# A sparse attention stage whose products of probabilities and values are made turned round, four heads side by side in 32-partition groups

## The chip, the core and the metric

The kernel runs on one core of a Trainium2 chip. The metric is the time of one execution on the device, in microseconds (us). The core's engines work in parallel and wait for each other by semaphores: TensorE (PE in the profile; PEld is its weight load), VectorE (DVE), ScalarE (ACT), GpSimd (POOL), and SyncE (SP), which issues DMAs.

## The reference, cut to what matters

The reference chains a token layer, a windowed attention, two expert layers and a delta rule. The change is in the token layer alone. It is computed for B = 32 sequences of L = 512 tokens of D = 128 numbers, with 8 heads of 16:

```python
k_top = max(1, int(L * TOP_FRAC))            # 102 of 512
q, k, v = (split_heads(x @ w + b) for w, b in ...)   # B, 8, 512, 16
_, top_idx = jax.lax.top_k(jnp.sum(q * q, axis=-1), k_top)
q = q * mask[..., None]                      # mask: only the 102 top rows stay
probs = jax.nn.softmax(jnp.einsum('bhld,bhmd->bhlm', q, k) * scale, axis=-1)
attn = jnp.einsum('bhlm,bhmd->bhld', probs, v)
attn_out = attn @ o_w + o_b
h1 = _layernorm(x + attn_out, ln1_g, ln1_b)
ff = jax.nn.relu(h1 @ f1_w + f1_b) @ f2_w + f2_b
h2 = _layernorm(h1 + ff, ln2_g, ln2_b)
fused = h2 + attn_out
...                                          # convolution of width 3, relu, maximum over pairs of tokens
```

A row that is not among the 102 has q = 0 and gets the mean of the values, so only 102 rows per head need real attention.

## The kernel before

A first stage finds the 102 rows of each head. The stage of the change, `token_layer`, then works through the 32 sequences in a software pipeline. Its `all_turns` calls, on every engine, `turn(n, b, o, f)` for i = -1 to 33: n = i + 1 is the sequence whose keys and values are projected, b = i the one whose scores and probabilities are made, o = i - 1 the one whose attention output is placed, projected and normalised and goes up into the feed-forward layer, and f = i - 2 the one that comes down from it, is normalised again and convolved. The order of the work on each engine is the order in which its `turn` is written; semaphores alone tie the engines.

For sequence b, half a batch of heads at a time, TensorE makes the scores of four heads in four banks (`score`, L551, q and k being 32 rows per pair of heads, so four row groups of the array). VectorE takes the least (`least_score`, L858), ScalarE the exponential (`raise_scores`, L726), a tile of 102 x 512 per head. TensorE turns it into four blocks of 128 x 102 in one bank, `turned` (`turn_probs`, L559), ScalarE copies it to `probsT` (L733). Then `sum_values(b, m)` (L572) multiplies for head m: the weights are the 128 x 102 blocks of `probsT`, and 17 columns of `v1` stream past them, 16 of values and one of ones, whose sum is the denominator. The result, 102 x 17 per head, stands beside the others in the bank `sums`. VectorE divides (`divide`, L872 to L879), takes the mean off and splits the result into three bf16 parts (`split`, L885 to L891), and TensorE puts the rows at their places in 512 by products with 0/1 matrices (`place_outputs`, L585), which VectorE makes (`mark_place`, L834). The output is turned, projected, added to x (`add_x`, L902 and L906), normalised (statistics L811, L814; `inverse_root` L427, L430 and `gain_shift_1` L444, L447 on GpSimd; `normalize` L820 on VectorE), turned (`turn_h1`, L497), copied to `h1T` (L742), and goes through `up` (L612) into the four score banks, four `rectify` (two on ScalarE, L746, two on VectorE, L912) and, in the next turn, `down` (L623). `add_h1` (L919) adds it. GpSimd also issues the gathers of the queries of sequence b + 2 (`gather`, L418).

The banks `sums` are two, one for even and one for odd sequences, and hold, one after the other, the keys, the values, the head sums, the placed output, its transpose, the projection and `h1` turned. The waits at the head of each function keep that order:

```python
def project_keys(i):
    ...
    pe.wait_ge(o_scaled, i - 1)
def project_values(i):
    ...
    pe.wait_ge(ao_ready, i - 1)
def score(i, half):
    ...
    pe.wait_ge(ff_act, 2 * (i - 1))
    pe.wait_ge(ff_dve, 2 * (i - 1))
def divide(i):
    dve.wait_ge(o_done, H0 * (i + 1))
```

## Time and profile before

| | |
|---|---|
| runs | 4370.89, 4374.6, 4381.64 us (median 4374.6) |
| profiled execution, its own time | 4369.31 us |
| span of its records | 4367.5 us |
| mean granted clock of TensorE | 0.849 of full speed |
| token layer, full turns | from 233 to 1139 us of the span |
| TensorE, VectorE, ScalarE, GpSimd busy in the span | 76%, 59%, 36%, 49% |

Times in the rows are microseconds from the start of the span. The span is what lies between the first and the last record; the time of an execution is a little longer. A row of the timeline has the start, the length, the engine, the line of the kernel, the operation with output and inputs, and how many instructions were merged into it; in brackets stands how long the engine had been idle before it and what ended that.
### The profile page before, as it was taken

To read this page: it belongs to the slowest core of one execution; us is meant where nothing else is said; L and a number is where in the kernel's file an instruction comes from. 1 tells how busy PE (TensorE), PEld (TensorE's weight loads), DVE (VectorE), ACT (ScalarE), POOL (GpSimd) and SP (SyncE) were. 2 spreads that over 40 slices of the span, in tenths; PEclk is the share of its full clock that TensorE was granted. 3 is DMA by queue.
4 is the path that set the end of the run, shared out by engine and by line. 5 is a ranking of instruction groups with operands and counts; after the bars stand their busy time and mean duration, and the time that the engine had idled before them with its cause. 6 is when DMAs were issued, how large, how long until landed. Compare 5 with 4: busy or idle time off the path is not lost. (4 is left out here: it accounts for less than half of the span.)

```text
span 4367.5 us, 70461 instructions
## 1 busy us (share of the span) xinstructions
PE 3298.2 (76%) x23804; PEld 2599.8 (60%) x23804; DVE 2598.0 (59%) x7588; ACT 1593.4 (36%) x3152; POOL 2137.3 (49%) x2266
## 2 busy tenths in 40 slices
PE   5499999999969999999841257637777775999960
PEld 4377777777646666666631245436666664888860
DVE  5567676767546666666447961156776776355542
ACT  3144444444336566665510132212222221444430
POOL 0366666666344444444220017702466767766666
PEclk6599999999889999999955557769988887999985
DMA  5100000000072000000013014420001114666662
GB/s 155 35 20 18 23 18 22 18 22 18 4 313 84 1 1 1 1 1 1 1 39 87 0 35 88 83 74 1 15 30 34 36 34 116 212 208 204 203 189 58
DMA packets 230375, 273.12 MB, mean 63 GB/s; under 512 B 44138, under 2 KB 155626, under 8 KB 229994
## 3 DMA queue, kind: packets, MB, share of 16 engines
q1 hardware_dynamic: 184618, 206.62, 14.9%
q0 software_dynamic: 45440, 62.34, 6.5%
q8 instruction: 191, 3.13, 0.3%
q14 instruction: 126, 1.03, 0.1%
HBM read 129.17 MB, written 139.49 MB: 62 GB/s over the span
## 5 line engine op out<-in xcount | busy, mean ns | idle before, releaser
L2642 POOL DMA_INDIRECT pair_rows<-f_n,f_slots x384 | 379.1, 987 | 160.2 <-issue 108.8
L2654 POOL DMA_INDIRECT f_gath<-done_rows,f_slots x384 | 362.4, 944 | 173.7 <-issue 115.5
L1177 POOL TENSOR_TENSOR w_qk<-w_t 128x512 f32<-128x512 f32 x128 | 162.7, 1271 | 386.1 <-DVE w_t L1448 386.1
L418 POOL DMA_INDIRECT t_q_top<-q_rows,t_top_col x256 | 290.0, 1133 | 96.0 <-issue 70.8
L1470 DVE CUSTOM_DVE_ANT_0 w_masked<-w_bank,w_win_mask 128x128 f32<-128x128 f32 (+1 forms) x512 | 162.1, 354 | 222.1 <-PE w_bank L1269 222.1
L1373 ACT ACTIVATE w_probs<-w_masked,w_bias,w_root 128x128 f32<-128x128 f32 (+1 forms) x512 | 252.7, 542 | 74.3 <-DVE w_bias L1474 74.3
L572 PEld LDWEIGHTS t_sums<-t_v,t_probsT 128*102 128x102 f32 x2048 | 221.5, 178 | 42.7 <-issue 36.1
L733 ACT COPY t_probsT<-t_turned 128x408 f32<-128x408 f32 x256 | 126.9, 496 | 309.9 <-PE t_turned L559 309.9
L2732 PE MATMUL f_bank<-d_mid,d_inv 128*128 128x128 f32 x768 | 179.2, 332 | 70.0 <-ACT d_mid L2971 70.0
L572 PE MATMUL t_sums<-t_v,t_probsT 128*102 128x17 f32 x2048 | 222.0, 242 | 4.8 <-ACT t_probsT L733 4.3
L3394 DVE COPY f_hidT<-f_bank 64x512 f32<-64x512 f32 x160 | 109.2, 682 | 177.7 <-PE f_bank L2903 176.9
L1382 ACT COPY w_probsT<-w_bank 128x384 f32<-128x384 f32 x256 | 123.0, 480 | 250.6 <-PE w_bank L1278 250.6
L2725 PE MATMUL f_bank<-d_inv,d_g_low 128*128 128x128 f32 x768 | 130.0, 318 | 99.5 <-DVE d_inv L3140 70.8
L3140 DVE TENSOR_TENSOR d_inv<-d_inv,f_bank 128x512 f32<-128x512 f32 x160 | 105.7, 682 | 165.0 <-PE f_bank L2735 165.0
L1291 PE MATMUL w_bank<-w_v,w_probsT 128*128 128x65 f32 x1536 | 200.7, 267 | 0.0
L726 ACT ACTIVATE t_probs<-t_score,t_low 102x512 f32<-102x512 f32 x256 | 164.3, 689 | 83.3 <-DVE t_low L858 83.3
L1291 PEld LDWEIGHTS w_bank<-w_v,w_probsT 128*128 128x128 f32 x1536 | 192.4, 192 | 0.1
L2732 PEld LDWEIGHTS f_bank<-d_mid,d_inv 128*128 128x128 f32 x768 | 138.1, 231 | 90.3 <-ACT d_mid L2971 90.3
L1189 POOL TENSOR_TENSOR w_root<-w_root,w_half_neg 128x16 f32<-128x16 f32 x64 | 186.2, 2910 | 5.0
L2725 PEld LDWEIGHTS f_bank<-d_inv,d_g_low 128*128 128x128 f32 x768 | 111.0, 219 | 123.6 <-DVE d_inv L3140 91.4
L2911 PE MATMUL f_bank<-f_w,f_hidT 64*128 x1280 | 183.3, 284 | 0.8 <-DVE f_hidT L3394 0.8
L2892 PE MATMUL f_bank<-f_w,f_xgT 128*128 x1280 | 172.5, 279 | 0.0
(437 smaller groups left out, 9162.3 us busy)
## 6 DMA issues: line engine op xcount, KB each, us to landing
pair_rows<-w_zeros SPq DMA_DIRECT2D x80, 512.0 KB, 6.5
f_xg<-pair_rows SPq DMA_DIRECT2D x160, 256.0 KB
done_rows<-f_yg SPq DMA_DIRECT2D x160, 256.0 KB
q_xT<-in_xT SPq DMA_DIRECT2D x32, 256.0 KB, 2.8
q_rows<-q_q SPq DMA_DIRECT2D x32, 256.0 KB, 2.8
t_xT<-in_xT SPq DMA_DIRECT2D x32, 256.0 KB, 2.7
t_x<-in_x SPq DMA_DIRECT2D x32, 256.0 KB, 2.8
sum<-r_zeros SPq DMA_DIRECT2D x16, 512.0 KB, 6.0
```

Source lines behind the costliest of these rows:

```text
L418: pool.indirect_dma_start(out=q_top[u][0:TOP, h * HD0:(h + 1) * HD0], out_offset=None, in_=dram["q_rows"], in_offset=bass.IndirectOffsetOn ...
L572: ins = nc.tensor.matmul(sums_bank[u][0:TOP, h * (HD0 + 1):(h + 1) * (HD0 + 1)], probsT[:, m % 2, t, :], v1[u][:, t, h, :], start=(t == 0) ...
L726: nc.scalar.activation(probs[0:TOP, m, :], score_bank[m % HALF_HEADS][0:TOP, :], ACT.Exp, bias=low[i % 2][0:TOP, h:h + 1], scale=-1.0).the ...
L1189: nc.gpsimd.tensor_tensor(root[u][:, :, w, :], root[u][:, :, w, :], half_neg[:, 0:PT * H1].rearrange("p (t h) -> p t h", t=PT), ALU.pow)\
L1291: ins = nc.tensor.matmul(dst, probsT[u][:, h % 2, j * P:(j + 1) * P], v_sb[u][:, kt, h, :], start=(kt == 0), stop=(j != 1))
L1373: nc.scalar.activation(probs[u][:, h % 2, cols], masked[u][:, h % 2, cols], ACT.Exp, bias=bias[u][:, h, t:t + 1], scale=root[u][:, t, 0, h ...
L2642: pool.indirect_dma_start(out=keep.pair_rows[c], out_offset=bass.IndirectOffsetOnAxis(ap=slots[:, t * TOP_K + k:t * TOP_K + k + 1], axis=0 ...
L2654: pool.indirect_dma_start(out=gath[t % GATHERED][:, k, :], out_offset=None, in_=keep.done_rows[c], in_offset=bass.IndirectOffsetOnAxis(ap= ...
L2725: ins = nc.tensor.matmul(ps_mid(u)[:, t * P:(t + 1) * P], g_low[u][q][:, t, l - 1, :], inv[u][q][:, t, 0, :], start=True, stop=True)
L2732: ins = nc.tensor.matmul(ps_inv[u][:, lo:lo + P], inv[u][q][:, t, 1, :], mid[:, u, t, :], start=True, stop=True)
L2892: ins = nc.tensor.matmul(ps_13[:, j * 2 * I1:(j + 1) * 2 * I1], xgT[n % 2][:, j * P:(j + 1) * P], w13[:, :, :].rearrange("p e i -> p (e i) ...
L2911: ins = nc.tensor.matmul(ps_y[:, j * D:(j + 1) * D], hidT[n % 2][:, j * P:(j + 1) * P], w2[:, :, :].rearrange("p e d -> p (e d)")[:, bass. ...
```

## The change

The product of probabilities and values is turned round. The weights are now `v1` (128 x 32: 16 columns of values, one of ones, 15 of zeros, `v1` being widened for it), and the 102 columns of `probsT` stream; the output, 32 x 102, is a group of 32 partitions, and four heads go into the four groups of one bank. `sum_values` is called twice per sequence (half 0 and 1) instead of eight times, each time with 16 products. `probsT` now holds all eight heads. ScalarE copies the 128 x 204 result to `oT`, and TensorE turns it back in two transposes (`turn_sums`), in the next turn, behind `score(b, 0)`. `divide` on VectorE moves behind the four `least_score`. All four `rectify` are now on ScalarE, `up` is one piece, and `turn_queries` goes ahead of `turn_h1`.

```diff
@@ -278,14 +278,15 @@
-        v1 = two("v1", [P, LT, H0, HD0 + 1])
+        v1 = two("v1", [P, LT, H0, 2 * HD0])
...
-        probsT = sb("probsT", [P, 2, LT, TOP])
+        probsT = sb("probsT", [P, H0, LT, TOP])
+        oT = sb("oT", [P, 2, TOP])
@@ -389,16 +390,17 @@
+                    nc.gpsimd.memset(v1[u][:, :, :, HD0 + 1:], 0.0).then_inc(const, 1)
...
...
@@ -561,17 +562,28 @@
-                def sum_values(i, m):
-                    u, h = i % 2, HEADS[m]
-                    if m == 0:
+                def sum_values(i, half):
+                    u = i % 2
+                    if half == 0:
                         pe.wait_ge(v_ready, i + 1)
...
                             pe.wait_ge(h1T_ready, i - 1)
-                    pe.wait_ge(probsT_ready, H0 * i + m + 1)
+                    pe.wait_ge(probsT_ready, H0 * i + HALF_HEADS * (half + 1))
                     for t in range(LT):
-                        ins = nc.tensor.matmul(sums_bank[u][0:TOP, h * (HD0 + 1):(h + 1) * (HD0 + 1)],
-                                               probsT[:, m % 2, t, :], v1[u][:, t, h, :],
-                                               start=(t == 0), stop=(t == LT - 1))
+                        for j in range(HALF_HEADS):
+                            ins = nc.tensor.matmul(
+                                sums_bank[u][2 * HD0 * j:2 * HD0 * (j + 1), TOP * half:TOP * (half + 1)],
+                                v1[u][:, t, 2 * j + half, :], probsT[:, HALF_HEADS * half + j, t, :],
+                                start=(t == 0), stop=(t == LT - 1), skip_group_check=True)
+                            if t == LT - 1:
+                                ins.then_inc(oT_done, 1)
+
+                def turn_sums(i):
+                    pe.wait_ge(oT_ready, i + 1)
+                    for half in range(2):
+                        lo = 2 * TOP + P * half
+                        ins = nc.tensor.transpose(sums_bank[i % 2][0:TOP, lo:lo + P], oT[:, half, :],
+                                                  keep.ident[:, :])
                     ins.then_inc(o_done, 1)
@@ -606,15 +618,14 @@
-                def up(i, chunks):
+                def up(i):
                     pe.wait_ge(h1T_ready, i + 1)
-                    for c in chunks:
+                    for c in range(FC):
                         nc.tensor.matmul(score_bank[c][:, :], f1_w[:, c * P:(c + 1) * P], h1T[:, :],
...
                 def down(i):
-                    pe.wait_ge(ff_act, 2 * (i + 1))
-                    pe.wait_ge(ff_dve, 2 * (i + 1))
+                    pe.wait_ge(ff_ready, FC * (i + 1))
                     if i:
@@ -648,6 +659,8 @@
                         score(b, 0)
+                    if o is not None:
+                        turn_sums(o)
                     if f is not None:
@@ -655,53 +668,44 @@
                     if b is not None:
-                        sum_values(b, 0)
                         turn_probs(b, 1)
...
                     if b is not None:
-                        sum_values(b, 1)
                         score(b, 1)
...
                         mean_value(b)
-                        sum_values(b, 2)
                         turn_probs(b, 3)
...
                     if b is not None:
-                        sum_values(b, 3)
+                        sum_values(b, 0)
                         turn_probs(b, 4)
...
                     if b is not None:
-                        sum_values(b, 4)
                         turn_probs(b, 5)
...
                     if b is not None:
-                        sum_values(b, 5)
                         turn_probs(b, 6)
+                    if n is not None:
+                        turn_queries(n, b, f)
                     if o is not None:
                         turn_h1(o)
-                    if n is not None:
-                        turn_queries(n, b, f)
-                    if b is not None:
-                        sum_values(b, 6)
-                    if o is not None:
-                        up(o, (0, 1))
                     if b is not None:
...
                     if o is not None:
-                        up(o, (2, 3))
+                        up(o)
                     if f is not None:
...
                     if b is not None:
-                        sum_values(b, 7)
+                        sum_values(b, 1)
@@ -728,9 +732,9 @@
                     act.wait_ge(probs_turned, H0 * i + m + 1)
-                    if H0 * i + m >= 2:
-                        act.wait_ge(o_done, H0 * i + m - 1)
-                    nc.scalar.copy(probsT[:, m % 2, :, :].rearrange("p t r -> p (t r)"),
+                    if i:
+                        act.wait_ge(oT_done, H0 * (i - 1) + HALF_HEADS * (m // HALF_HEADS + 1))
+                    nc.scalar.copy(probsT[:, m, :, :].rearrange("p t r -> p (t r)"),
                                    turned_bank[:, 0:LT * TOP]).then_inc(probsT_ready, 1)
@@ -744,7 +748,12 @@
                     nc.scalar.activation(ff[:, c, :], score_bank[c][:, :], ACT.Relu,
-                                         bias=f1_b[:, c:c + 1]).then_inc(ff_act, 1)
+                                         bias=f1_b[:, c:c + 1]).then_inc(ff_ready, 1)
+
+                def copy_oT(i):
+                    act.wait_ge(oT_done, H0 * (i + 1))
+                    nc.scalar.copy(oT[:, :, :].rearrange("p g r -> p (g r)"),
+                                   sums_bank[i % 2][:, 0:2 * TOP]).then_inc(oT_ready, 1)
@@ -792,11 +801,13 @@
                         copy_h1T(o)
-                        rectify(o, 0)
                     if b is not None:
...
                     if o is not None:
-                        rectify(o, 2)
+                        for c in range(FC):
+                            rectify(o, c)
+                    if b is not None:
+                        copy_oT(b)
                     if f is not None:
@@ -859,7 +870,13 @@
-                    return sums_bank[i % 2][0:TOP, 0:H0 * (HD0 + 1)].rearrange("p (h c) -> p h c", h=H0)
+                    return sums_bank[i % 2][0:TOP, 2 * TOP:2 * TOP + 2 * P].rearrange(
+                        "p (g j c) -> p j g c", g=2, j=HALF_HEADS)
+
+                def by_side(ap):
+                    return ap.rearrange("p (j g) c -> p j g c", g=2)
+
+                inverse = o_scale[0:TOP, :].rearrange("p (j g) -> p j g", g=2)
@@ -868,11 +885,11 @@
                 def divide(i):
-                    dve.wait_ge(o_done, H0 * (i + 1))
-                    nc.vector.reciprocal(o_scale[0:TOP, :], sums_of(i)[:, :, HD0]).then_inc(inverse_ready, 1)
+                    dve.wait_ge(o_done, i + 1)
+                    nc.vector.reciprocal(inverse, sums_of(i)[:, :, :, HD0]).then_inc(inverse_ready, 1)
                     dve.wait_ge(inverse_ready, i + 1)
-                    nc.vector.tensor_tensor(top3, sums_of(i)[:, :, 0:HD0],
-                                            o_scale[0:TOP, :].unsqueeze(2).broadcast_to([TOP, H0, HD0]),
+                    nc.vector.tensor_tensor(by_side(top3), sums_of(i)[:, :, :, 0:HD0],
+                                            inverse.unsqueeze(3).broadcast_to([TOP, HALF_HEADS, 2, HD0]),
                                             ALU.mult).then_inc(o_scaled, 1)
@@ -907,11 +924,6 @@
-                def rectify(i, c):
-                    dve.wait_ge(ff_done, FC * i + c + 1)
-                    nc.vector.tensor_scalar(ff[:, c, :], score_bank[c][:, :], f1_b[:, c:c + 1], 0.0,
-                                            ALU.add, ALU.max).then_inc(ff_dve, 1)
-
                 def add_h1(i):
@@ -929,12 +941,11 @@
                 def turn(n, b, o, f):
-                    if o is not None:
-                        divide(o)
                     if b is not None:
...
                     if o is not None:
+                        divide(o)
                         split(o)
@@ -968,9 +979,6 @@
                         spread_queries(n)
-                    if o is not None:
-                        rectify(o, 1)
-                        rectify(o, 3)
```

On TensorE, from the last turn of probabilities but one to the start of `down` in the next turn, stood before:

```order
L559 MATMUL t_turned<-keep_ident,t_probs 128x102 x4
L497 MATMUL t_sums<-keep_ident,t_h 128x128 x4
L525 MATMUL t_mixed<-keep_ident,t_q_top 128x102
L572 MATMUL t_sums<-t_v,t_probsT 102x17 x4
L612 MATMUL t_score<-t_h1T,t_f_w 128x512 x2
L559 MATMUL t_turned<-keep_ident,t_probs 128x102 x4
L612 MATMUL t_score<-t_h1T,t_f_w 128x512 x2
L644 MATMUL t_mixed<-keep_ident,t_yT 128x128 x2
L572 MATMUL t_sums<-t_v,t_probsT 102x17 x4
L551 MATMUL t_score<-t_kT,t_q_diag 102x512 x4
L623 MATMUL t_mixed<-t_f_w,t_ff 128x128 x16
```

and now, at the same place (L574 is the new product, L585 the turning back of `oT`, L624 `up`):

```order
L560 MATMUL t_turned<-keep_ident,t_probs 128x102 x4
L527 MATMUL t_mixed<-keep_ident,t_q_top 128x102
L499 MATMUL t_sums<-keep_ident,t_h 128x128 x4
L560 MATMUL t_turned<-keep_ident,t_probs 128x102 x4
L624 MATMUL t_score<-t_h1T,t_f_w 128x512 x4
L655 MATMUL t_mixed<-keep_ident,t_yT 128x128 x2
L574 MATMUL t_sums<-t_probsT,t_v 32x102 x16
L552 MATMUL t_score<-t_kT,t_q_diag 102x512 x4
L585 MATMUL t_sums<-keep_ident,t_oT 102x128 x2
L634 MATMUL t_mixed<-t_f_w,t_ff 128x128 x16
```

The second turn of probabilities went ahead of `up`, the group of 16 products took the place of the last of the eight groups, and two transposes came between `score` and `down`.

On VectorE, at the start of a turn, stood before (L872 to L879 are `divide`, L858 `least_score`, L885 to L891 `split`):

```order
L912 TENSOR_SCALAR t_ff<-t_score,t_f_b 128x512 x2
L872 RECIPROCAL t_o_scale<-t_sums 102x8
L874 TENSOR_TENSOR t_o_top<-t_sums,t_o_scale 102x128
L879 TENSOR_TENSOR t_o_top<-t_o_top,t_v_mean 102x128
L858 TENSOR_REDUCE t_low<-t_score 102x1 x4
L885 CAST t_o_part<-t_o_top 102x128
L887 TENSOR_TENSOR t_o_rest<-t_o_top,t_o_part 102x128
L889 CAST t_o_part<-t_o_rest 102x128
L891 TENSOR_TENSOR t_o_part<-t_o_rest,t_o_part 102x128
L919 TENSOR_TENSOR t_z<-t_mixed,t_z 128x512
```

and now:

```order
L869 TENSOR_REDUCE t_low<-t_score 102x1 x4
L889 RECIPROCAL t_o_scale<-t_sums 102x8
L891 TENSOR_TENSOR t_o_top<-t_sums,t_o_scale 102x128
L896 TENSOR_TENSOR t_o_top<-t_o_top,t_v_mean 102x128
L902 CAST t_o_part<-t_o_top 102x128
L904 TENSOR_TENSOR t_o_rest<-t_o_top,t_o_part 102x128
L906 CAST t_o_part<-t_o_rest 102x128
L908 TENSOR_TENSOR t_o_part<-t_o_rest,t_o_part 102x128
L931 TENSOR_TENSOR t_z<-t_mixed,t_z 128x512
```

The two rectifiers are gone from here, and `divide` stands behind the four `least_score` instead of ahead of them.

## Rows read from the trace of the kernel before

**Rows 1.** The page: the span, and busy time of each engine.

```profile
span 4367.5 us, 70461 instructions
...
PE 3298.2 (76%) x23804; PEld 2599.8 (60%) x23804; DVE 2598.0 (59%) x7588; ACT 1593.4 (36%) x3152; POOL 2137.3 (49%) x2266
```

**Rows 2.** Windows of all engines: stretch, length, busy by engine, granted clock, DMA share.

```profile
607.75:638.48 30.73, 28.72 (x295) 22.54 (x295) 21.85 (x56) 13.54 (x25) 19.40 (x20) 1.00 0.10 20
233.29:1138.70 905.41, 867.88 (x8555) 676.88 (x8555) 632.58 (x1626) 392.21 (x725) 549.17 (x537) 0.96 0.09 19
684.90:688.30 3.40, 2.02 (x17) 1.81 (x17) 3.29 (x12) 1.92 (x4) 2.91 (x3) 0.95 0.31 84
688.30:695.10 6.80, 6.80 (x21) 4.13 (x20) 2.33 (x7) 0.50 (x1) 5.23 (x7) 0.53 0.16 42
```

**Rows 3.** Timeline of TensorE in one turn; the first row is of an early turn.

```profile
226.56 3.76 PE L612 MATMUL t_score<-t_h1T,t_f_w 128*128 128x512 f32 x4
...
607.75 1.12 PE L551 MATMUL t_score<-t_kT,t_q_diag 32*102 32x512 f32 x8
608.80 3.84 PE L623 MATMUL t_mixed<-t_f_w,t_ff 128*128 128x128 f32 x32
612.48 0.52 PE L559 MATMUL t_turned<-keep_ident,t_probs 102*128 102x102 f32 x4
...
625.77 1.13 PE L514 MATMUL t_sums<-t_v_w,t_xT 128*128 128x128 f32 x8 [1.38 <-DVE t_ao_shift L906]
626.73 0.81 PE L572 MATMUL t_sums<-t_v,t_probsT 128*102 128x17 f32 x8
627.39 0.55 PE L559 MATMUL t_turned<-keep_ident,t_probs 102*128 102x102 f32 x4
...
632.17 0.66 PE L497 MATMUL t_sums<-keep_ident,t_h 128*128 128x128 f32 x4 [0.59 <-POOL t_h L447]
...
633.50 1.98 PE L612 MATMUL t_score<-t_h1T,t_f_w 128*128 128x512 f32 x4
...
635.67 1.90 PE L612 MATMUL t_score<-t_h1T,t_f_w 128*128 128x512 f32 x4
637.41 0.38 PE L644 MATMUL t_mixed<-keep_ident,t_yT 128*128 128x128 f32 x2
637.63 0.81 PE L572 MATMUL t_sums<-t_v,t_probsT 128*102 128x17 f32 x8
638.51 1.12 PE L551 MATMUL t_score<-t_kT,t_q_diag 32*102 32x512 f32 x8
```

**Rows 4.** Timeline of VectorE in the same turn.

```profile
607.72 0.21 DVE L872 RECIPROCAL t_o_scale<-t_sums 102x8 f32<-102x8 f32 x1
...
608.29 0.29 DVE L879 TENSOR_TENSOR t_o_top<-t_o_top,t_v_mean 102x128 f32<-102x128 f32 x1
608.86 2.48 DVE L858 TENSOR_REDUCE t_low<-t_score 102x1 f32<-102x512 f32 x4 [0.28 <-PE t_score L551]
611.26 0.22 DVE L885 CAST t_o_part<-t_o_top 102x128 bf16<-102x128 f32 x1
...
612.68 0.69 DVE L919 TENSOR_TENSOR t_z<-t_mixed,t_z 128x512 f32<-128x512 f32 x1 [0.28 <-PE t_mixed L623]
...
637.62 0.75 DVE L912 TENSOR_SCALAR t_ff<-t_score,t_f_b 128x512 f32<-128x512 f32 x1 [1.34 <-PE t_score L612]
```

**Rows 5.** Timeline of GpSimd in the same turn.

```profile
617.28 1.27 POOL L459 TENSOR_TENSOR t_h<-t_h,t_ln_g 128x512 f32<-128x512 f32 x1 [1.30 <-DVE t_h L820]
...
626.83 0.21 POOL L427 TENSOR_TENSOR t_rstd<-t_mean_var,t_eps 128x4 f32<-128x4 f32 x1
...
629.47 1.30 POOL L444 TENSOR_TENSOR t_h<-t_h,t_ln_g 128x512 f32<-128x512 f32 x1 [1.31 <-DVE t_h L820]
```

**Rows 6.** The page's costliest groups: the copies of turned probabilities.

```profile
L733 ACT COPY t_probsT<-t_turned 128x408 f32<-128x408 f32 x256 | 126.9, 496 | 309.9 <-PE t_turned L559 309.9
```

**Rows 7.** Timeline of GpSimd at the start of the stage.

```profile
144.62 0.56 POOL L393 IOTA t_iota_i<- 128x512 int32 x1
```

More of the change, by code:

```diff
@@ L328, in token_layer @@
         scores_done = [sem(f"scores_done{j}") for j in range(4)]
-        low_ready, probs_ready, probs_turned, probsT_ready, o_done = map(
-            sem, ("low_ready", "probs_ready", "probs_turned", "probsT_ready", "o_done"))
+        low_ready, probs_ready, probs_turned, probsT_ready, oT_done, oT_ready, o_done = map(
+            sem, ("low_ready", "probs_ready", "probs_turned", "probsT_ready", "oT_done", "oT_ready", "o_done"))
         inverse_ready, o_scaled, o_centred, part0_ready, rest_ready, part1_ready, parts_ready = map(
@@ L356, in token_layer @@
         ALL_WEIGHTS = 16 * len(loads)
-        CONSTS = 9
+        CONSTS = 11
         HEADS = (0, 2, 4, 6, 1, 3, 5, 7)
@@ L395, in _ @@
                 nc.gpsimd.memset(head_mask[:, :], -(float(HD0) ** -0.5)).then_inc(const, 1)
-                pool.wait_ge(const, 7)
+                pool.wait_ge(const, 9)
                 nc.gpsimd.affine_select(out=head_mask[:, :], in_=head_mask[:, :], compare_op=ALU.is_ge,
@@ L400, in _ @@
                                         channel_multiplier=1).then_inc(const, 1)
-                pool.wait_ge(const, 8)
+                pool.wait_ge(const, 10)
                 nc.gpsimd.affine_select(out=head_mask[:, :], in_=head_mask[:, :], compare_op=ALU.is_ge,
@@ L544, in score @@
                         if i >= 2:
-                            pe.wait_ge(ff_act, 2 * (i - 1))
-                            pe.wait_ge(ff_dve, 2 * (i - 1))
+                            pe.wait_ge(ff_ready, FC * (i - 1))
                     else:
```

2 lines of the change are left out of this document (1 added, 1 removed).

## The prediction

> **What bounds the kernel now.** I read the page first: TensorE is busy 76% of a span of 4367.5 us [rows 1]. A share over the whole span says nothing of one stage, so I took the windows of the stage that is changed. In one full turn of its loop (607.75 to 638.48) TensorE is busy 28.72 of 30.73 us, VectorE 21.85, GpSimd 19.40, ScalarE 13.54 [rows 2]. It looks like a stage bound by TensorE, from which any removed matmul should come back as time. But what matters is which wait ends last, so I followed one turn in the timeline, engine by engine. I call T the start of `score(b, 0)`, 607.75; the next T is 638.51 [rows 3]: a turn is 30.76 us.
>
> TensorE waits only twice, and both waits name other engines: 1.38 us in front of `project_values` for VectorE's `ao_shift`, and 0.59 us in front of `turn_h1` for GpSimd's `h1` [rows 3]. So there is a chain through the other engines that is as long as TensorE's own work. It runs: the score matmuls release VectorE's four `least_score` at T + 1.11 (608.86); `split` follows at 611.26, `add_h1` at 612.68 after 0.28 us of waiting for `down` [rows 4]; then statistics and the second normalisation, which releases GpSimd at 617.28 for gain and shift, gathers and `shift_x`, one behind the other, until `inverse_root(o)` starts at 626.83 with no idle time noted before it; then the first normalisation, `gain_shift_1` at 629.47 [rows 5], `turn_h1` at 632.17, the copy `h1T`, `up` at 633.50 [rows 3]. `up` writes the four score banks, so the next `score` can't be before it. This closes the loop: T to `up` is 25.75 us through VectorE and GpSimd, `up` to the next T is 5.01 us on TensorE.
>
> **The change, part by part.** What TensorE does in a turn besides is only worth something where it stands on that loop.
>
> 1. Removed: eight groups `sum_values`, each 4 products in two passes of fp32. From 626.73 to the next group at 627.39 is 0.66 us for 8 passes, 0.083 us each [rows 3]. Eight groups are 5.3 us per turn. Only the last of them, m = 7, stands between `up` and the next T.
>
> 2. Added: two groups of 16 products, 32 passes each. The weights are now 32 columns of `v1` instead of 102 of `probsT`, and 102 columns stream instead of 17. Half of `up` streams 512 columns in four passes in 1.74 us (635.67 to 637.41) [rows 3], 0.435 each, so 102 columns take 0.087 us. The trace of before shows no product in column groups. The nearest row from below is `score`, whose four row groups together take 1.12 us for 8 passes of 512 columns [rows 3], where one after another would take 3.5 us: side by side they cost what one costs. The bound from above is one after another. Side by side a half is 8 x 0.087 = 0.70 us; one after another 32 x 0.087 = 2.78 us. I take the first, as it is the same machine with groups on the other side. Going into such groups costs something: from `sum_values` m = 7 to `score` is 0.88 us (637.63 to 638.51) for 8 passes worth 0.66, so 0.22 us of entry [rows 3]. After the change there are two entries behind `up`, one into the column groups and one into the row groups.
>
> 3. The piece from `up` to T: before 5.01. After: 2 x 1.74 for `up` (the turn of probabilities between the halves moves ahead of `up`, into the wait for `h1T`) + 0.22 for `turn_pooled` + 0.70 + 2 x 0.22 = 4.84 us. Gain 0.17.
>
> 4. Moved: `divide`. Before, it ran from 607.72 to 608.58, while TensorE did the scores, and cost nothing [rows 4]; its cover is gone, because the sums are turned back by `turn_sums` only after `score(b, 0)`, so VectorE takes the four `least_score` first and then `divide`, 0.86 us, and `split` behind it. Queued behind it are `add_h1`, the statistics and all that follows to `up`. It gives back the 0.28 us for which `add_h1` waited: net + 0.58 us. (`down` is later by `turn_sums`, two passes, 0.23 us from 32 in 3.68 for `down`, 608.80 to 612.48 [rows 3], still ahead of `add_h1`, which now starts 0.58 later.)
>
> 5. That shift is not absorbed on the way. The normalisation comes 0.58 later, GpSimd's row of work up to 626.83 follows it without a gap [rows 5], so `turn_h1` and `up` come 0.58 later.
>
> 6. Moved from VectorE to ScalarE: two rectifiers. VectorE was idle there (1.34 us before the second) [rows 4], so it gains nothing. On ScalarE the last one ends about 0.2 + 0.69 us behind `up`, at 4.4 of the 4.84 us: hidden; with a margin of 0.4 us. The copy `oT` (a copy of twice the columns takes 0.50 us [rows 6]) runs during `score`: hidden. The other waits that the change adds, on `probsT` of all heads, fall where TensorE has time.
>
> 7. Start and end: two memsets of 480 columns on GpSimd ahead of the first gathers, by the 512 columns of an iota in 0.56 us [rows 7], 1.1 us; at the end the copy and turning lie once on the path, about 0.8 us.
>
> Sum: + 0.58 - 0.17 = + 0.41 us per turn, times the 31 turns that have both a b and an o, 12.7 us, plus 1.9: + 14.6 us. Against the profiled execution, 4369.3 us, that is 4383.9; the median of the runs, 4374.6, lies 5.3 above it, so 4389. Of the 5.3 us that part 1 takes from TensorE, 16 x 0.087 + 2 x 0.22 + 0.23 = 2.1 go to the new work, and 3.2 become idle time.
>
> A rule speaks against part 2. First the rows: `down` has 128 columns of weights and 128 streaming, both near 0.11 us by the rate above, and comes to 0.115 us a pass [rows 3], so loading hides behind streaming when all rows are in use. The Trainium skill (TensorE: Matmul & The Clock Gate, "The mechanism") says a weight load overlaps a matmul in flight only where the row group differs; all four column groups use all rows. In its sentence on the background buffer it allows what the rows show, so the trace and the narrower rule disagree. By the rule the loads of 32 columns would be laid bare.
>
> **The clock.** One more thing moves. In the 3.40 us from 684.90 TensorE was busy 2.02 us, and from 688.30 to 695.10 the granted clock was 0.53, nearly all of it at the lower level of 1.2 GHz, where the matmuls took twice as long [rows 2]. Over the 29 turns from 233.29 to 1138.70 (905.41 us) [rows 2] this costs 905.41 - 29 x 30.76 = 13.4 us already. After the change the idle time in front of `project_values` grows from 1.38 to 1.38 + 0.58 + 4 x 0.66 - 1.14 - 0.23 = 3.2 us, and that in front of `turn_h1` from 0.59 to 0.59 + 2 x 0.66 = 1.9 us. So the clock will fall more often; but what it slows then is `project_values` and the convolution, with 1.9 us of slack behind them. A fall of 3.4 us at half pace costs 1.7 and is absorbed; one of 6.8 us, as in [rows 2], costs 3.4 and leaves 1.5. I take these to cost what they cost now, 13 us in all, between two ends: nothing (-13), or falls that reach `up`.
>
> **The rivals.**
> - *Faster: TensorE is what bounds, and the chain follows it.* Then the 3.2 us per turn of above come back: 31 x 3.2 = 100 us, 4275; half of it 4325. For it: TensorE 93% busy. Against: its two waits name VectorE and GpSimd. It decides if the work between T + 1.11 and `h1` can run ahead of the scores; I find nothing in it that can. 0.17.
> - *The clock falls cost nothing any more:* 14.6 - 13.4, 4376. TensorE's slack speaks for it. 0.13.
> - *The clock falls during `up`.* Passes of `up` at the lower level took 3.76 us where they take 1.98 [rows 3]. A fall of 3.4 us adds 1.7 us on the loop; in every turn 53 us, 4441; I'd expect some 4430. For it: only `turn_h1`, the queries and one turn of probabilities stand in the 3.2 us ahead of `up`. Against: in the turn shown they hold only two groups of products more, and `up` ran at full clock. 0.12.
> - *The column groups don't run side by side.* `up` to T becomes 3.48 + 0.22 + 2.78 + 0.44 = 6.92, + 2.49 us per turn, + 77 us, 4454. With only the loads laid bare, 32 x 0.083 x 32/102 = 0.83 us per half, + 1.24 per turn, + 38 us, 4415. 0.13 for both.
> - *Forecast:* the loop through VectorE and GpSimd stays the bound and grows by 0.4 us: 4370 to 4405, 0.45.
>
> **How the numbers follow.** A measurement of this kernel tells about 0.3%, 13 us, from no change. The forecast is just beyond that, so of its 0.45 I give 0.20 to the same and 0.25 to slower. With the rivals: faster 0.17; the same 0.20 + 0.13 = 0.33; slower 0.25 + 0.12 + 0.13 = 0.50. Predicted 4389. The range goes up to 4450, just short of groups one after another, and down to 4350, which leaves out most of the faster case.
>
> **What the profile after would show.** Turns of 31.2 us between full-clock starts; TensorE busy for some 25 us of each, waiting about 3 us for `ao_shift` and 1.9 us for `h1`; `divide` between `least_score` and `split`; from `up` to `score` 4.8 us; each group of 32 passes near 0.7 to 0.9 us; `inverse_root(o)` on GpSimd again without idle time before it. Wrong would be: a half of 2.8 us (groups one after another), `add_h1` not later than T + 5 (something else carried the chain), `up` taking over 4 us (clock), or a turn under 30 us, which would mean that the loop I followed was not the bound.

## The result, and the profile after

The changed kernel took 4347.8 us (median of 4 runs, 4344.1 to 4351.8), the kernel before on the same chip 4375.4 (4 runs, 4370.9 to 4381.6): ratio 0.9936, 95% interval 0.9919 to 0.9953. It is 28 us faster, where 4389 and "slower" were forecast; it lies 2 us below the range.

The page after, span and busy times (before: [rows 1]):

```profile
span 4342.4 us, 70555 instructions
...
PE 3176.4 (73%) x23867; PEld 2448.6 (56%) x23868; DVE 2554.8 (59%) x7524; ACT 1639.5 (38%) x3248; POOL 2138.7 (49%) x2268
```

One full turn and the 29 full turns after, in windows of all engines (before: the first two of [rows 2]):

```profile
594.21:625.20 30.99, 25.60 (x302) 18.43 (x298) 20.47 (x54) 14.84 (x28) 19.43 (x19) 1.00 0.09 20
218.90:1122.75 903.85, 775.29 (x8613) 555.19 (x8613) 592.18 (x1566) 432.47 (x811) 549.66 (x537) 0.96 0.09 19
```

TensorE lost 3.1 us of work per turn (28.72 to 25.60; 3.2 forecast) and the turn became longer, 30.76 to 30.99 us. The 29 turns together gave 1.3 us by the starts of their scores (the stretch in [rows 2] begins 0.2 us ahead of its score, which started at 233.52). The stage's middle is thus what the prediction said it would be: not bound by TensorE. TensorE's timeline of that turn:

```profile
609.08 0.91 PE L574 MATMUL t_sums<-t_probsT,t_v 128*32 128x102 f32 x32 [1.01 <-ACT t_probsT L737]
...
612.77 1.13 PE L516 MATMUL t_sums<-t_v_w,t_xT 128*128 128x128 f32 x8 [1.84 <-DVE t_ao_shift L923]
...
619.18 0.66 PE L499 MATMUL t_sums<-keep_ident,t_h 128*128 128x128 f32 x4 [1.17 <-POOL t_h L449]
...
620.51 3.70 PE L624 MATMUL t_score<-t_h1T,t_f_w 128*128 128x512 f32 x8 [0.32 <-ACT t_h1T L746]
624.05 0.38 PE L655 MATMUL t_mixed<-keep_ident,t_yT 128*128 128x128 f32 x2
624.36 0.91 PE L574 MATMUL t_sums<-t_probsT,t_v 128*32 128x102 f32 x32
625.20 1.12 PE L552 MATMUL t_score<-t_kT,t_q_diag 32*102 32x512 f32 x8
626.25 0.43 PE L585 MATMUL t_sums<-keep_ident,t_oT 128*102 128x128 f32 x2
```

and VectorE's behind the score (before: [rows 4]):

```profile
626.34 2.48 DVE L869 TENSOR_REDUCE t_low<-t_score 102x1 f32<-102x512 f32 x4 [7.92 <-PE t_score L552]
628.74 0.20 DVE L889 RECIPROCAL t_o_scale<-t_sums 102x8 f32<-102x8 f32 x1
...
629.62 0.23 DVE L902 CAST t_o_part<-t_o_top 102x128 bf16<-102x128 f32 x1
...
630.68 0.69 DVE L931 TENSOR_TENSOR t_z<-t_mixed,t_z 128x512 f32<-128x512 f32 x1
```

The reader sees the loop with T = 625.20: the four `least_score` at T + 1.14, `divide` 0.88 us with nothing before it, `add_h1` at T + 5.48 (before T + 4.93) without its wait. T to `up` is 26.30 us (594.21 to 620.51; before 25.75), `up` to T 4.69 (before 5.01): + 0.55 - 0.32 = + 0.23 us.

**Where the 25.1 us came from.** Between the two profiled executions (spans 4367.5 and 4342.4) I took the start of each `score(b, 0)` from TensorE's timeline. The table has the distances; "full turns" are the 29 from the third on, "clean" is the full turn that recurs without a low clock, "excess" is 29 x (mean - clean). The last of the 29 has no n and is some 1.5 us shorter than the others in nearly every kernel.

| kernel | products | first turn | second | clean | mean of full turns | excess |
|---|---|---|---|---|---|---|
| before | old | 26.98 | 35.74 | 30.76 | 31.21 | 13 |
| after | new | 17.45 | 31.13 | 30.99 | 31.17 | 5 |
| e1_one_group | new, one after another | 23.43 | 33.96 | 33.05 | 34.11 | 31 |
| e2_vector_longer | new | 18.19 | 32.07 | 31.60 | 32.12 | 15 |
| e3_tensor_longer | new | 17.34 | 31.05 | 30.98 | 31.18 | 6 |
| e4_order_alone | old | 25.68 | 36.88 | none | 35.21 | |
| e5_rest_alone | old | 31.56 | 38.68 | 30.44 | 31.31 | 25 |
| e6_sums_early | new | 18.62 | 31.27 | 30.42 | 30.62 | 6 |
| e7_before_warm | old | 31.55 | 37.75 | 30.76 | 31.47 | 21 |
| e8_after_warm | new | 17.68 | 31.27 | 30.99 | 31.17 | 5 |
| e9_bank_by_bank | new | 17.90 | 29.80 | 30.32 | 30.61 | 8 |
| e10_bank_warm | new | 18.73 | 30.57 | 30.33 | 30.62 | 9 |
| e11_before_filled | old | 21.85 | 36.88 | 30.76 | 31.72 | 28 |
| e12_after_filled | new | 18.64 | 30.39 | 30.99 | 31.17 | 5 |

From before to after: first turn - 9.5, second - 4.6, full turns - 1.3 (+ 6.7 by the clean turn, - 8 by the excess), from the last `score(b, 0)` to the first copy of the next stage on ScalarE 98.1 to 93.4, - 4.7, ahead of the first score - 0.5; that leaves 4.5 for the later stages, whose code is the same. Those two last differences prove little: in the profiles of kernels with before's products this way took 91.2 to 98.1 us, and the untouched later stages took 3123.4 to 3132.4 us in all profiles. The first two turns are what stands out, and the prediction had given start and end + 1.9 us. The windows of the first turn, before, then after:

```profile
170.80:197.78 26.98, 22.64 (x131) 17.08 (x131) 8.40 (x18) 9.65 (x18) 12.61 (x13) 0.63 0.11 23
```

```profile
170.32:187.77 17.45, 13.42 (x131) 8.28 (x131) 8.44 (x18) 9.55 (x18) 10.68 (x12) 0.77 0.16 35
```

VectorE has 8.4 us of work in it and TensorE 22.64, later 13.42. In the first turn there is no o and no f: none of the normalisations and GpSimd's steps that make the loop. What is left is TensorE with ScalarE's copies between, and the granted clock is at 0.63 and 0.77. The second turn was at 0.68 before and 0.78 after:

```profile
197.78:233.52 35.74, 30.76 (x252) 22.66 (x252) 16.63 (x43) 12.09 (x22) 16.61 (x16) 0.68 0.09 18
```

```profile
187.77:218.90 31.13, 24.31 (x257) 15.80 (x254) 15.84 (x40) 13.83 (x25) 18.51 (x18) 0.78 0.10 21
```

### The profile page after: what moved, and what is told of

It reads as the page before. It is cut to its first block and busy times, and to the rows that moved or that the text cites. A ratio compares the mean times of both kernels' runs of the same rounds, so it can differ in the third digit from the quotient of the medians.

```text
span 4342.4 us, 70555 instructions
## 1 busy us (share of the span) xinstructions
PE 3176.4 (73%) x23867; PEld 2448.6 (56%) x23868; DVE 2554.8 (59%) x7524; ACT 1639.5 (38%) x3248; POOL 2138.7 (49%) x2268
## 5 line engine op out<-in xcount | busy, mean ns | idle before, releaser
L869 DVE TENSOR_REDUCE t_low<-t_score 102x1 f32<-102x512 f32 x256 | 158.6, 680 | 255.5 <-PE t_score L552 255.5
L845 DVE TENSOR_SCALAR t_place<-t_iota_h,keep_top_f 102x512 bf16<-102x512 f16 x256 | 174.5, 713 | 0.0
```

Source lines behind the costliest of these rows:

```text
L845: nc.vector.tensor_scalar(place[i % 2][0:TOP, h, :], iota_h[0:TOP, :], top_f32[0:TOP, i, h:h + 1], None, ALU.is_equal).then_inc(place_read ...
```

## The experiments

Theory A, from the prediction: in the full turns the loop through VectorE and GpSimd is the bound, and TensorE's work counts only between `up` and T. Rival B: TensorE is what bounds, everywhere. The first six kernels test this and split the change; the other six go to the first turn and the best order.

**e1_one_group: the column groups.** All four heads of a half go into the same 32 partitions, so the heads overwrite each other.

```
-  sums_bank[u][2 * HD0 * j:2 * HD0 * (j + 1), ...],
+  sums_bank[u][0:2 * HD0, ...],
```

> The changed kernel, but the four heads of a half all write to the first group of 32 partitions, one over the other, so TensorE can't do them side by side; the output is not the reference's. In the changed kernel 32 passes take 0.84 us and a full turn 30.99 us. One after another they should take 32 x 0.087 = 2.8 us. Theory A (a full turn is the loop score, VectorE, GpSimd, h1, up, score): the first half lies in TensorE's idle time and costs nothing, the second lies between up and score, so + 1.9 us per turn, 32.9 us, and some 4 us more in the first turn: about 4348 + 63 = 4411 us. Theory B (TensorE's work sets the turn): both halves count, + 3.9 us per turn, about 4470 us.

4444.8 us, ratio 1.0172 (1.0143 to 1.0201). TensorE's timeline:

```profile
723.92 2.96 PE L574 MATMUL t_sums<-t_probsT,t_v 128*32 128x102 f32 x32 [1.01 <-ACT t_probsT L737]
726.81 0.57 PE L560 MATMUL t_turned<-keep_ident,t_probs 102*128 102x102 f32 x4
...
735.72 4.59 PE L624 MATMUL t_score<-t_h1T,t_f_w 128*128 128x512 f32 x8
740.15 0.38 PE L655 MATMUL t_mixed<-keep_ident,t_yT 128*128 128x128 f32 x2
```

A half takes 2.89 us (723.92 to 726.81) instead of 0.84: side by side is shown, and the forecast's upper bound of 2.78 for the other case was near. The clean turn grows by 2.06 us, 30.99 to 33.05, which is one half. But only 5 of the 29 turns were clean. In most of the others the clock was low in `turn_h1` and the start of `up`, 4.43 us from `up` to `turn_pooled` instead of 3.54. The expectation had the first and missed the second. The same happens in e4_order_alone below. The first turn grew from 17.45 to 23.43 us. Its halves took 2.89 and 4.46 us (the second at a low clock) instead of 0.84 each, 5.7 of the 6.0 us: there both halves count in full, as rival B has it.

**e2_vector_longer: work on the loop.** Three adds on VectorE between `divide` and `split`.

```
+  for r in range(3):
+      nc.vector.tensor_tensor(idle3[r], top3, top3, ALU.add)...
```

> The changed kernel with three more additions of 102 x 128 on VectorE between divide and split, about 0.29 us and a gap each, 0.9 to 1.0 us per turn, written to tiles that nobody reads. Theory A: they lie on the loop, so the full turn grows by the same 0.9 to 1.0, from 30.99 to 31.9 or 32.0 us, and the kernel by about 29 us, 4377. Theory B: VectorE is busy 59% and has 7.9 us of idle time in each turn, so nothing changes, 4348.

4381.6 us, ratio 1.0016 (1.0006 to 1.0026), 34 us above the changed kernel. VectorE's timeline has the adds with no wait behind them:

```profile
611.14 0.70 DVE L906 TENSOR_TENSOR t_idle<-t_o_top 102x128 f32<-102x128 f32 x3
611.75 0.22 DVE L907 CAST t_o_part<-t_o_top 102x128 bf16<-102x128 f32 x1
...
612.80 0.68 DVE L936 TENSOR_TENSOR t_z<-t_mixed,t_z 128x512 f32<-128x512 f32 x1
```

The adds took 0.61 us (611.14 to 611.75) where 0.9 to 1.0 were expected, and the clean turn went from 30.99 to 31.60, + 0.61: the piece behind the score is on the loop with its full length. The mean turn grew by more, 0.95; the other 0.34 us are low clock, of which this kernel has more (excess 15 us instead of 5): 12 of the 29 turns have a second fall of 3.4 us some 20 us behind T, and 7 have one of 6.8 us.

**e3_tensor_longer: work beside the loop.** Eight more transposes in `turn_fused`, ahead of the wait for `ao_shift`.

```
+  for r in range(2):
+      transpose(mixed_bank, h1[i % 2])
```

> The changed kernel with turn_fused done three times over, eight more transposes (about 0.9 us per turn) on TensorE, in front of project_values, where it is idle for 1.84 us. Theory A: nothing in the full turns, 30.99 us, and at most 1 or 2 us in all, 4348 to 4350; if anything, more activity there makes fewer falls of the clock. Theory B: + 0.9 us per turn, 4376.

4354.1 us, ratio 0.9956 (0.9938 to 0.9973). TensorE's timeline:

```profile
612.12 1.48 PE L499 MATMUL t_mixed<-keep_ident,t_h 128*128 128x128 f32 x12
614.57 1.13 PE L516 MATMUL t_sums<-t_v_w,t_xT 128*128 128x128 f32 x8 [0.98 <-DVE t_ao_shift L925]
```

The wait shrank from 1.84 to 0.98 us and the clean turn stayed at 30.98. A and not B, in the full turns. The 6 us above the changed kernel are not in the turns: its first, second and mean turns are the same to 0.1 us. They lie ahead of the first score, behind the last one and in the later stages, where the profiles scatter.

**e4_order_alone: what the order does.** The kernel before with its old products, in two groups of four heads at the places of the new ones.

```
-  def sum_values(i, m):
+  def sum_values(i, half):
...
+      for m in range(HALF_HEADS * half, HALF_HEADS * (half + 1)):
```

> The kernel before with the order of the change alone: probsT for all eight heads, and the products (old form, 102 columns of weights, 17 streaming) in two groups of four heads at the two places of the changed kernel; divide, rectifiers and up as before. Before: first turn 27.0 us from score to score, full turns 30.76. Theory A: three more heads' products, 3 x 0.66 = 2.0 us, stand behind up, so full turns of about 32.7 us, which lengthens the kernel by some 60 us, to about 4425; but the first turn gets shorter than before, about 21 us, since a turn of probabilities no longer waits behind the product of the head before: that would say that much of the gain at the start of the stage is the order. If instead the first turn stays at 25 us or more, that gain came from the passes saved.

4485.3 us, ratio 1.0252 (1.0233 to 1.0271). TensorE's timeline:

```profile
717.71 3.28 PE L614 MATMUL t_score<-t_h1T,t_f_w 128*128 128x512 f32 x4 [0.58 <-ACT t_h1T L737]
...
723.53 2.97 PE L574 MATMUL t_sums<-t_v,t_probsT 128*102 128x17 f32 x32
726.43 1.12 PE L551 MATMUL t_score<-t_kT,t_q_diag 32*102 32x512 f32 x8
```

Four heads' old products cost 2.90 us in one piece (723.53 to 726.43); behind `up` this stands wholly on the loop, and half of `up` took 3.07 us (717.71 to 720.78), low again. The full turns came to 35.2 us, not 32.7, and the kernel to 4485, not 4425: no turn was free of a low clock. At this place grouping doesn't pay with the old products. The first turn was 25.68 at a mean granted clock of 0.63, as before, so the order alone gives 1.3 us there; 21 were expected if the order were much of it.

**e5_rest_alone: the other moves.** The kernel before with four rectifiers on ScalarE, `up` in one piece, `turn_queries` and the last turn of probabilities ahead.

```
-  up(o, (0, 1))
...
-  up(o, (2, 3))
...
+  turn_probs(b, 7)
+  up(o, (0, 1, 2, 3))
```

> The kernel before with the small edits alone: all four rectifiers on ScalarE, up in one piece, the last turn of probabilities ahead of up, queries ahead of turn_h1; the products stay as they were, a head at a time. Theory A: the 0.35 us of the turn of probabilities leave the piece between up and score, but 0.1 to 0.3 of it come back, because the product and the turn together are longer than the wait for h1T: full turns of 30.5 to 30.7 us instead of 30.76, and 2 to 8 us less in all, 4368 to 4373; the first turn stays at 27 us. Theory C (the gain of the change comes from these edits): 4350.

4371.3 us, ratio 0.9986 (0.9977 to 0.9995). The clean turn is 0.32 us shorter, 30.44, but the excess is 25 us instead of 13 and the first turn 31.56. The median is 6 us below before's on the same chip (2 to 10 by the interval), so the moves alone give at most a part of the 28 us.

**e6_sums_early: an order after theory A.** If only the loop counts, the second half of the products and the turning of the sums belong ahead of `up` and T, and `divide` back in front of `least_score`. The last turn of probabilities goes ahead of `turn_h1`, and ScalarE copies `oT` ahead of its rectifiers.

```
   turn_h1(o)
...
+  sum_values(b, 1)
...
   up(o)
+  turn_sums(b)
...
   turn_pooled(f)
-  sum_values(b, 1)
...
```

> The changed kernel rearranged: the last turn of probabilities and the second group of products stand ahead of up (in the wait for h1 and its copy), oT is copied ahead of the rectifiers, turn_sums comes right behind up in the same turn, and divide is ahead of least_score again. Theory A: the 0.58 us of divide leave the loop and the piece from up to score shrinks from 4.69 to about 4.45 (then the last rectifier holds it), so full turns of about 30.2 us instead of 30.99: 24 us less, 4324. Theory B: TensorE does the same work, no change, 4348.

4330.5 us, ratio 0.9893 (0.9878 to 0.9908), faster than both; 4324 was expected. TensorE's timeline, then VectorE's:

```profile
615.12 0.91 PE L574 MATMUL t_sums<-t_probsT,t_v 128*32 128x102 f32 x32
615.96 3.70 PE L624 MATMUL t_score<-t_h1T,t_f_w 128*128 128x512 f32 x8
619.50 0.38 PE L585 MATMUL t_sums<-keep_ident,t_oT 128*102 128x128 f32 x2
619.72 0.38 PE L655 MATMUL t_mixed<-keep_ident,t_yT 128*128 128x128 f32 x2
620.53 1.12 PE L552 MATMUL t_score<-t_kT,t_q_diag 32*102 32x512 f32 x8 [0.43 <-ACT t_ff L750]
```

```profile
619.92 0.21 DVE L888 RECIPROCAL t_o_scale<-t_sums 102x8 f32<-102x8 f32 x1 [5.39 <-PE t_sums L585]
...
621.64 2.48 DVE L868 TENSOR_REDUCE t_low<-t_score 102x1 f32<-102x512 f32 x4 [0.86 <-PE t_score L552]
...
625.45 0.69 DVE L930 TENSOR_TENSOR t_z<-t_mixed,t_z 128x512 f32<-128x512 f32 x1 [0.28 <-PE t_mixed L634]
```

`divide` lies in idle time again and `add_h1` is at T + 4.92, with the 0.28 us of waiting that it had before. The clean turn is 30.42. `up` to T is 4.57: a new wait of 0.43 us for the last rectifier took most of what the products had left.

**e9_bank_by_bank: that wait.** e6_sums_early with each bank's rectifier waited for by itself.

```
-  if i >= 2:
-      pe.wait_ge(ff_ready, FC * (i - 1))
...
+  if half == 0 and i >= 2:
+      pe.wait_ge(ff_ready, FC * (i - 2) + j + 1)
   nc.tensor.matmul(score_bank[j][0:TOP, :], ...
```

> The order of e6_sums_early (products and turning of the sums ahead of the score), and score(b, 0) waits for the rectifier of each bank by itself, not for all four. In e6_sums_early score(b, 0) starts 0.43 us late for the last rectifier. If the loop runs through the start of the score to VectorE's four least_score, one behind the other, which theory A says, then only the first bank's start matters and the turn falls from 30.41 by 0.3 to 0.4 us to about 30.05; 31 turns are 9 to 12 us: 4318 to 4322 us, ratio 0.986 to 0.987. Rival: the four matmuls count by the last of them, or the turn is held by another wait of the same length (down, whose last rectifier comes no earlier, then add_h1): no gain, 4330 us, ratio 0.9893.

4329.1 us, ratio 0.9903 (0.9887 to 0.9920): no gain. TensorE's timeline, then a row of VectorE's:

```profile
616.24 1.51 PE L552 MATMUL t_score<-t_kT,t_q_diag 32*102 32x512 f32 x8
617.68 3.84 PE L634 MATMUL t_mixed<-t_f_w,t_ff 128*128 128x128 f32 x32
```

```profile
621.55 0.69 DVE L930 TENSOR_TENSOR t_z<-t_mixed,t_z 128x512 f32<-128x512 f32 x1 [0.65 <-PE t_mixed L634]
```

The score starts 4.07 us behind `up` (612.17), 0.5 us earlier, but takes 1.44 instead of 1.05 until `down`, and `add_h1` waits 0.65 us for `down`: T + 5.31. The clean turn gained 0.10 us, not 0.35. The rival of the expectation was right: TensorE's `score` and `down` in a row are now as long as VectorE's way.

**The first turn: e7_before_warm and e8_after_warm.** Both kernels with work on TensorE in the wait ahead of the first score.

```
+  if i == 0 and half == 0:
+      for c in range(FC):
+          nc.tensor.matmul(score_bank[c][:, :], f1_w[:, c * P:(c + 1) * P], f1_w[:, :], ...)
```

> The kernel before, with four matmuls of 512 columns (those of up's shape, of weights, into the still unused score banks) put on TensorE in the 8.85 us in which it waits for the first q_diag. They cost 3.5 us at the upper and 7.4 us at the lower level of the clock, so they are over when q_diag comes, and their results are overwritten. What is at issue is the 9.5 us by which the changed kernel's first turn (17.45 us from score to score, against 26.98) is shorter, and the 4.6 us of its second. Theory C (clock): TensorE runs at the lower level until the middle of the first turn, and the changed kernel only comes out of it earlier. Then busy work ahead of the first score brings the clock up before it; before's first turn falls from 26.98 to about 20 us, its second from 35.74 to about 31, and the kernel is 7 to 12 us faster than before, ratio 0.997 to 0.998. Theory W (work): the first turn is short because eight groups of products became two; then before's first turn stays within 2 us of 26.98, ratio 1.000.

> The changed kernel with the same four matmuls ahead of its first score. Theory C: its first turn, which is at the lower level until the second score, falls from 17.45 to about 14 to 15 us, so that the difference between the two warmed kernels is 4 to 6 us in the first turn, where it is 9.5 unwarmed, and near nothing in the second, where it is 4.6. Median 4343 to 4347 us. Theory W: the difference in the first turn stays near 9.5 us.

Neither came: 4377.5 us, ratio 1.0009 (0.9999 to 1.0018), and 4348.6, ratio 0.9945 (0.9929 to 0.9962). In e7_before_warm the extra matmuls were over after 4.3 us, 5.1 us of waiting followed (4.2 and 5.6 in e8_after_warm), and the score ran at the lower level. The window of the first turn in e7_before_warm:

```profile
170.11:201.66 31.55, 27.30 (x131) 21.37 (x132) 8.40 (x18) 9.66 (x18) 12.62 (x13) 0.50 0.10 20
```

The granted clock was 0.50 from end to end and the turn took 31.55 us, with the same instructions that took 26.98 in the kernel before. So the clock moves this turn by several us, but this pair doesn't say how much of the 9.5 is clock.

**e11_before_filled and e12_after_filled.** More of it: eight matmuls ahead, and six fills of four transposes in the waits of turn 0.

```
+  if i == 0 and m in (0, 1, 2, 4, 5, 6):
+      for t in range(4):
+          nc.tensor.transpose(mixed_bank[:, t * P:t * P + TOP], keep.ident[0:TOP, :], ...)
```

> The kernel before, with TensorE kept at work in its first turn: eight matmuls of 512 columns ahead of the first score (7 of the 8.85 us of waiting at the upper level of the clock), and four turns of the identity into the unused mixed_bank behind six of the eight turn_probs of turn 0, where TensorE waits 0.59 us for the copy. In e7_before_warm, with four matmuls and 5.1 us of waiting behind them, the clock had risen and was at the lower level again when the score came, and the whole first turn ran there, in 31.55 us. What is at issue is how much of the first turn's difference (26.98 against 17.45) is work and how much is clock. From rows: at the upper level a head takes 1.88 us in before (turn of its probabilities, copy, products, from one turn to the next) and 1.22 in the changed kernel, which pays 0.91 for each half: 8 x 0.66 - 2 x 0.91 = 3.5 us by the work. Theory C: if the clock holds, before's first turn is 19 to 20 us, 7 to 8 less than 26.98, with no instruction of its own changed, and the kernel is 7 to 12 us faster than before, ratio 0.997 to 0.998. Theory W: it stays at 25 to 27. If the clock falls all the same, the first turn is about 31.5 and nothing is decided on the size.

> The changed kernel with the same eight matmuls and the same six fills. Theory C: the part ahead of 177.15, which ran at the lower level, goes at the upper: first turn 15 to 16 us instead of 17.45, so that with both clocks up the two kernels' first turns differ by the 3.5 to 4.5 us of the work. Median 4345 to 4348. Theory W: the difference stays at 9.5 us.

4366.6 us, ratio 0.9985 (0.9975 to 0.9995), and 4345.7, ratio 0.9933 (0.9917 to 0.9950). The window of the first turn in e11_before_filled:

```profile
171.09:192.94 21.85, 18.09 (x156) 14.51 (x155) 8.37 (x18) 9.57 (x18) 11.54 (x12) 0.93 0.12 29
```

With the clock at 0.93 the old products' first turn took 21.85 us, though TensorE had more to do: 5.1 us less than before, and the median was 6 us lower. That part is clock; 19 to 20 us had been expected. The other 4.4 us to the 17.45 of the changed kernel go with the products; by the work alone, from one turn of probabilities to the next at the upper level, the rows give 1.88 us a head before (186.53 to 188.41) and 1.22 after (184.58 to 185.80), 8 x 0.66 less 2 x 0.91, 3.5 us. In e12_after_filled the clock was at 0.53 from 175 to 180 all the same and the turn took 18.64, not 15 to 16, with its own fills in it; so the changed kernel's first turn with the clock up throughout was not seen, and the split is good to a us or two.

**e10_bank_warm.** e9_bank_by_bank with the matmuls ahead.

> e9_bank_by_bank with the four matmuls of e7_before_warm and e8_after_warm ahead of the first score. By theory C it is another 2 to 5 us faster than e9_bank_by_bank, 4315 to 4318 us; by theory W the same as e9_bank_by_bank.

4327.2 us, ratio 0.9896 (0.9880 to 0.9913); its first turn, 18.73, didn't gain. e6_sums_early, e9_bank_by_bank and e10_bank_warm can't be told apart; all beat both kernels.

## Why the prediction was wrong

**Parts 1 and 2, removed and added work: right.** TensorE's work fell by 3.1 us per turn, 3.2 forecast. A half took 0.84 us (624.36 to 625.20); 0.92 with its entry was forecast. A load and its matmul took 0.026 us (0.84 / 32) side by side, and 0.090 us (2.89 / 32) one after another in e1_one_group, where the streaming alone was put at 0.087. Whoever had gone by the narrower rule of the Trainium skill (TensorE: Matmul & The Clock Gate, "The mechanism"), which lets a load overlap only where the row group differs, would have had 32 bare loads per half. The trace doesn't show them.

**Parts 3 to 5, the loop: right, a little mis-sized.** T to `up` became 26.30 us, forecast 25.75 + 0.58 = 26.33. `up` to T became 4.69, forecast 4.84: `up` took 3.54, not 3.48, but `turn_pooled` with the entry behind it 0.31, not 0.44, and the half with its entry 0.84, not 0.92. So the clean turn is + 0.23, not + 0.41, and 29 turns + 6.7, not + 11.9. e2_vector_longer (0.61 us put on the loop, + 0.61) and e3_tensor_longer (nothing beside it) show that the loop is the bound there, against the first rival. The idle time came where it was forecast: 1.84 + 1.01 us around `project_values` (3.2 forecast), 1.17 + 0.52 around `turn_h1` (1.9 forecast).

**Part 6, hidden work: right.** The last rectifier ended 0.26 us ahead of T (624.94 to 625.20), 0.4 forecast; ScalarE's rows are

```profile
624.25 0.69 ACT L750 ACTIVATE t_ff<-t_score,t_f_b 128x512 f32<-128x512 f32 x1 [0.17 <-PE t_score L624]
625.41 0.33 ACT L755 COPY t_oT<-t_sums 128x204 f32<-128x204 f32 x1 [0.48 <-PE t_sums L574]
```

**Part 7, start and end: this is the step that failed.** It priced them at + 1.9 us, and the first two turns alone gave back 14.1. The memsets cost about what was said: from GpSimd's first memset of the stage to the first score it was 26.55 us before (144.25 to 170.80) and 27.44 after (142.88 to 170.32), 0.9 us more. The first score was 0.5 us earlier all the same, because the stage itself began 1.4 us earlier. GpSimd's timeline, before and then after:

```profile
144.25 0.20 POOL L387 MEMSET t_mean_w<- 128x128 f32 x1 [140.26 <-POOLq L235]
```

```profile
142.88 0.20 POOL L388 MEMSET t_mean_w<- 128x128 f32 x1 [138.89 <-POOLq L235]
...
143.15 0.50 POOL L393 MEMSET t_v<- 128x480 f32 x1
```

What was missing: I had read one full turn and used it for 31. In the first turn there is no o, so the loop that hides TensorE's savings isn't there, and the rival "TensorE is what bounds" is true of it: its two halves took 5.7 us longer in e1_one_group, and the turn grew by 6.0. Of its 9.5 us e11_before_filled gives 5.1 to the clock, and about 4 are left for the products, their order (1.3 by e4_order_alone) included. The second turn wasn't taken apart; it ran mostly at the lower level in every profile with old products (35.7 to 38.7 us, against 29.8 to 32.1 with the new ones side by side). With the granted clock at 0.68 of 35.74 us and 0.78 of 31.13, before had 9 us more at the lower level, which at half pace would be 4.6 us, an estimate that matches the difference but isn't shown to be its cause. How much the first two turns give depends on the clock of the execution: with the same or nearly the same first turns they took together 62.7 us before and 69.3 and 70.2 in e7_before_warm and e5_rest_alone, 58.7 in e11_before_filled with its waits filled, but 48.4 to 49.0 in the changed kernel, e3_tensor_longer, e8_after_warm and e12_after_filled.

**The clock: the second miss.** I had taken 13 us in both kernels. The excess in the table is 5 to 6 in the changed kernel and in the three others with its turn (e3, e8, e12), and 13, 21, 25 and 28 in the four with old products in eight groups (before, e7, e5, e11). The clock did fall more often, as forecast: 16 times in the 29 turns before and 21 times after, counted in the granted clock of windows of 0.5 us. But the mean granted clock is 0.96 in both; what differs is how long the falls are and where they lie. Before, 10 of them are 3.4 us long, some 10 us behind T, and cost 0.1 to 0.2 us each; the other 6 are 6.8 us long, and their turns take 32.3 to 33.6 us. After, none is longer than 3.4 us. 17 lie some 10 us behind T and cost 0 to 0.15 each, so the slack that the forecast gave them was there. In the other 4 turns, of 32.7 us, a second fall lies in `up`, which took 5.23 us instead of 3.54:

```profile
338.21 5.40 PE L624 MATMUL t_score<-t_h1T,t_f_w 128*128 128x512 f32 x8 [0.32 <-ACT t_h1T L746]
343.44 0.38 PE L655 MATMUL t_mixed<-keep_ident,t_yT 128*128 128x128 f32 x2
```

The 1.7 us are the price that the third rival had put on this, but it happened in 4 turns of 29. So the rivals about the clock were both partly true, and what the forecast left out is that the long falls of before might go. Why they went was not settled: e3_tensor_longer filled 0.86 us of idle time and kept the 21 falls of 3.4 us, e2_vector_longer, with more idle time, had 41, seven of them of 6.8 us, and e1_one_group, with more work, had 23, nearly all of them in `turn_h1` or `up`.

The sum by the measured terms: the clean turns + 6.7, the excess - 8, first and second turn - 14.1, and - 9.7 in the places where profiles of like code scatter by as much: - 25.1 us. Only the clean turns and the first turn were tested by experiments; the excess and the second turn are readings of profiles, and of the 9.7 us only 1.7 can be named: the last `up` of the stage took 5.23 us before and 3.53 after, as in turns with and without a low clock.

## What to carry to other kernels

Read the first and the last turns of a pipelined loop by themselves: a stage that is bound by another chain in its full turns can be bound by the engine you relieve in the turns where that chain is not yet there. Once the loop is known, place work by it: moving half the new products and the turning of sums off the piece from `up` to the score, and the division back under it, gave another 17 us beside the 28 of the change. And before a term "as now" is given to the clock, look at several profiles of like code; here it moved by 15 us.

## What was not expected of the hardware

- Four products in column groups of 32 took 0.84 us for 32 passes of 102 columns, 2.89 to 2.91 us in a single group, nearly 3.5 times as much.
- A first turn of the same instructions took 26.98 us at a mean granted clock of 0.63 and 31.55 at 0.50; matmuls that TensorE ran just before a wait of 5.1 us didn't help, as the clock was at 0.50 when the score came. With the wait filled it was at 1.00.
- The clock's falls can grow in number and cost less: 21 instead of 16 in 29 turns, but 5 us instead of 13, as none was longer than 3.4 us.
- The untouched later stages took 3123.4 to 3132.4 us, so profiles of single executions can't tell less than some 9 us outside the place of a change.
